# Order of the weight quarters among the first x tiles, and one spreading event in place of two

### Which function is being tuned?

```python
xn = _layernorm(x)                        # x: (4, 2048, 4096)
C_q, C_kv = xn @ Wq_d, xn @ Wkv_d         # 12 and 4 latent columns
scores = (C_q @ W_qk) . C_kv              # 32 heads of width 4, all keys of the sequence
s = softmax(scores / 2) @ (C_kv @ Wv_u) @ Wo + bo
base = xn @ base_W.T                      # 4096 x 4096
h = lora_A(xn) * top-2 gates              # 28 experts of rank 8
g = silu(base + lora_B(h))
out = x + s * g
```

### Which lines change?

The quarters of `la` and `bw0` are issued behind own tiles 0, 5, 13 and 21 instead of 1, 9, 17 and 25. The two spreading events become one: partitions 0 to 63 get the row of the first 512 tokens, partitions 64 to 127 that of the second, mean in one bank and mean square in the next, so that VectorE and ScalarE work on 512 columns instead of 1024. The latent rows are then made chunk by chunk from those halves.

```diff
-    B_STEP, L_STEP, K_STEP = (6, 8), 15, 23
-    for n in range(2):
-        extra_at[B_STEP[n]].append(("b", n, 0))
+    B_STEP, L_STEP, K_STEP = 6, 15, 23
+    extra_at[B_STEP].append(("b", 0, 0))
...
                 x_load(g, kt)
-                if kt % 8 == 1:
-                    i = kt // 8
+                if kt in (0, 5, 13, 21):
+                    i = (kt + 3) // 8
...
             if kind == "b":
                 pair_free(t, e)
-                row_spread(t, (24, 32)[n], 2 * (pair[e] % 3))
+                for b, row in enumerate((24, 32)):
+                    for c in range(2):
+                        rows = slice(64 * c, 64 * c + 64)
+                        mm = t.matmul(pair_bank(e, b)[rows], id_f[:, 64 * c + row:64 * c + row + 1].to_broadcast([128, 64]),
+                                      st_f[:, :], start=True, stop=True, skip_group_check=True)
+                mm.then_inc(p_bc, 1)
...
-                if u == B_STEP[1] + 2:
+                if u == B_STEP + 3:
                     s.wait_ge(v_var, 2)
-                    s.activation(var_f[:, :], var_f[:, :], AF.Ln).then_inc(a_ln, 1)
-                elif u == B_STEP[1] + 4:
+                    s.activation(var_f[:, 0:CH], var_f[:, 0:CH], AF.Ln).then_inc(a_ln, 1)
+                elif u == B_STEP + 5:
                     s.wait_ge(a_ln, 2)
-                    s.activation(var_f[:, :], var_f[:, :], AF.Exp, scale=-0.5).then_inc(a_rstd, 1)
+                    s.activation(var_f[:, 0:CH], var_f[:, 0:CH], AF.Exp, scale=-0.5).then_inc(a_rstd, 1)
...
+        def oth_latent_rows(v):
+            for c in range(2):
+                rows = slice(64 * c, 64 * c + 32)
+                v.scalar_tensor_tensor(h1_f[rows, 0:CH], h1_f[rows, 0:CH], ncs[rows, 0:1], st_f[rows, :], ALU.mult,
+                                       ALU.add).then_inc(v_lat, 1)
+            v.wait_ge(a_rstd, 2)
+            v.wait_ge(a_ck, 4)
+            for c in range(2):
+                rows = slice(64 * c, 64 * c + 32)
+                v.wait_ge(v_lat, 4 + c)
+                v.tensor_tensor(lat_f[:, tok(c)], h1_f[rows, 0:CH], var_f[rows, 0:CH], ALU.mult).then_inc(v_lat, 1)
...
-            if kind == "b" and n == 0:
+            if kind == "b":
                 v.wait_ge(p_bc, 3)
-                v.tensor_copy(h1_f[:, :], bank(2 * (pair[e] % 3), 2)).then_inc(v_mo, 1)
+                v.tensor_copy(h1_f[:, 0:CH], src).then_inc(v_mo, 1)
                 v.wait_ge(v_mo, 1)
-                v.tensor_tensor(var_f[:, :], h1_f[:, :], h1_f[:, :], ALU.mult).then_inc(v_mo, 1)
-            elif kind == "b":
-                v.wait_ge(p_bc, 4)
+                v.tensor_tensor(var_f[:, 0:CH], h1_f[:, 0:CH], h1_f[:, 0:CH], ALU.mult).then_inc(v_mo, 1)
                 v.wait_ge(v_mo, 2)
-                v.scalar_tensor_tensor(var_f[:, :], bank(2 * (pair[e] % 3), 2), EPS, var_f[:, :], ALU.add,
+                v.scalar_tensor_tensor(var_f[:, 0:CH], bank(2 * (pair[e] % 3) + 1), EPS, var_f[:, 0:CH], ALU.add,
                                        ALU.subtract).then_inc(v_var, 1)
```

More of the change, by code:

```diff
@@ L398, in pair_free @@
             elif kind == "b":
-                t.wait_ge(*((v_mo, 1), (v_var, 2))[n])
+                t.wait_ge(v_var, 2)
             elif kind == "q":
@@ L813, in av_out, with latent_rows @@
             v.tensor_copy(tbuf[:, 0:CH], bank(6)).then_inc(v_nd, 1)
-        def latent_rows(v, b, mean, rs):
+        def latent_rows(v):
             for c in range(2):
                 rows = slice(64 * c, 64 * c + 32)
-                v.scalar_tensor_tensor(lat_f[:, tok(c)], mean[rows, tok(c)], ncs[rows, 0:1], st_f[rows, :], ALU.mult,
+                v.scalar_tensor_tensor(lat_f[:, tok(c)], mean_f[rows, tok(c)], ncs[rows, 0:1], st_f[rows, :], ALU.mult,
                                        ALU.add).then_inc(v_lat, 1)
-            v.wait_ge(a_rstd, b + 1)
-            v.wait_ge(v_lat, 3 * b + 2)
-            v.tensor_tensor(lat_f[:, :], lat_f[:, :], rs[0:32, :], ALU.mult).then_inc(v_lat, 1)
+            v.wait_ge(a_rstd, 1)
+            v.wait_ge(v_lat, 2)
+            v.tensor_tensor(lat_f[:, :], lat_f[:, :], rstd[0:32, :], ALU.mult).then_inc(v_lat, 1)
+        def oth_latent_rows(v):
[9 more added lines that the diff above has]
+                v.tensor_tensor(lat_f[:, tok(c)], h1_f[rows, 0:CH], var_f[rows, 0:CH], ALU.mult).then_inc(v_lat, 1)
         def extra_out(v, e):
@@ L921, in prog_vector @@
             v.wait_ge(a_st, 1)
-            latent_rows(v, 0, mean_f, rstd)
+            latent_rows(v)
             g3 = lambda b: b.ap().rearrange("p (t e) -> p t e", t=NT)
@@ L1000, in oth_latents @@
             def oth_latents():
-                latent_rows(v, 1, h1_f, var_f)
-                v.wait_ge(v_lat, 6)
+                oth_latent_rows(v)
+                v.wait_ge(v_lat, 7)
                 for j in range(4):
```

### What does the profiler show before the change?

The page is one execution under the profiler, slowest core; times in us unless marked ns, Lnnn a source line. Parts: engine busy times, 40 slices in busy tenths (PEclk is TensorE's granted clock), DMA queues, the critical chain, the costliest instruction groups (busy, mean ns, idle before and its releaser), DMA issues.

```text
span 851.8 us, 15556 instructions; the slowest of 8 cores (843.4 to 851.8 us)
## 1 busy us (share of the span) xinstructions
PE 792.5 (93%) x5584; PEld 294.9 (35%) x5584; DVE 260.1 (31%) x362; ACT 606.1 (71%) x628; POOL 81.4 (10%) x157
## 2 busy tenths in 40 slices
PE   1988999999999999999999999999999999999894
PEld 0333443333333333333333333333333333334342
DVE  1000359943311112111001323231422222236687
ACT  2444366478888897888988778888878888892231
POOL 4236113000000000000000000000000000000000
PEclk9999999999999999999999999999999999999998
DMA  8999999880787777677888868995432354537898
GB/s 122 160 165 163 163 164 162 149 139 15 139 152 131 125 132 130 125 138 135 150 151 158 154 138 156 179 187 141 127 78 40 77 139 92 114 78 191 222 317 289
DMA packets 40041, 123.26 MB, mean 145 GB/s; under 512 B 4096, under 2 KB 5504, under 8 KB 32288
## 3 DMA queue, kind: packets, MB, share of 16 engines
q0 software_dynamic: 21840, 88.55, 62.3%
q1 hardware_dynamic: 18128, 33.71, 12.2%
HBM read 194.01 MB, written 16.78 MB: 247 GB/s over the span
## 4 chain that ended last, share of the span: by engine, by line
PE 74%; DMA 12%; issue 5%; ACT 4%; DVE 4%; POOL 0%; DVEq 0%; ACTq 0%; SPq 0%; POOLq 0%
PE arena L369 48%; PE arena L479 9%; PE arena L496 8%; DMA xb<-xT_own 5%; ACT pbuf L784 4%; DMA xr<-xT_own 4%; DMA bw<-bwl 3%; PE arena L461 2%; PE arena L444 2%; DVE xb L796 1%; PE arena L506 1%; PE arena L514 1%; DMA outT<-xr 1%; DVE tbuf L870 1%; DVE xr L878 1%
## 5 line engine op out<-in xcount | busy, mean ns | idle before, releaser
L784 ACT ACTIVATE pbuf<-arena 128x1024 bf16<-128x1024 f32 x512 | 490.7, 1024 | 97.0 <-PE arena L479 92.2
L369 PE MATMUL arena<-xb,bwr 128*128 128x512 bf16 x1920 | 473.9, 382 | 10.3 <-DVE fb L801 8.0
L369 PEld LDWEIGHTS arena<-xb,bwr 128*128 128x128 bf16 x1920 | 168.7, 98 | 261.8 <-issue 98.0
L801 DVE TENSOR_TENSOR fb<-arena,rstd 128x512 f16<-128x512 f32 x50 | 34.5, 691 | 273.8 <-PE arena L369 273.8
L479 PE MATMUL arena<-q,ckv 6*128 6x512 bf16 x1024 | 110.3, 384 | 4.4 <-ACT pbuf L784 4.0
L496 PE MATMUL arena<-pbuf,kaug 128*32 128x512 bf16 x1024 | 78.8, 384 | 0.0
L479 PEld LDWEIGHTS arena<-q,ckv 6*128 6x128 bf16 x1024 | 29.8, 91 | 118.6 <-issue 117.0
L699 ACT ACTIVATE xsq<-xb 128x1024 bf16<-128x1024 bf16 x32 | 33.7, 1056 | 41.1 <-DMA xb<-xT_own 38.5
L304 POOL DMA_DIRECT2D bwr<-bwl x28 | 14.8, 530 | 427.6 <-PE arena L369 416.9
L870 DVE SCALAR_TENSOR_TENSOR tbuf<-arena,boh,tbuf 128x512 f32<-128x512 f32 x64 | 45.0, 744 | 18.0 <-PE arena L461 18.0
L727 ACT ACTIVATE xsq<-xst 128x1024 bf16<-128x1024 bf16 x32 | 32.6, 1051 | 20.8 <-PE arena L507 11.5
(11 more groups left out here) (139 smaller groups left out, 426.6 us busy)
## 6 DMA issues: line engine op xcount, KB each, us to landing
wor<-wol POOLq DMA_DIRECT2D x32, 1024.0 KB, 14.1
bwr<-bwl POOLq DMA_DIRECT2D x28, 1088.0 KB, 10.8
xr<-xT_own SPq DMA_DIRECT2D x32, 512.0 KB, 7.7
outT<-xr SPq DMA_DIRECT2D x32, 512.0 KB, 6.5
xb<-xT_own POOLq DMA_DIRECT2D x32, 256.0 KB, 18.0
xst<-xT_oth POOLq DMA_DIRECT2D x32, 256.0 KB, 22.6
xst<-la POOLq DMA_DIRECT2D x4, 504.0 KB, 19.9
bwr<-bwl POOLq DMA_DIRECT2D x6, 256.0 KB, 22.9
```

Source lines behind the costliest of these rows:

```text
L369: return t.matmul(bank(k), w, x, start=(ki == 0), stop=(ki == NKI - 1), skip_group_check=True)
L784: s.activation(pslot(u, half), bank(p, 2), AF.Exp).then_inc(a_exp, 1)
L801: v.tensor_tensor(fslot(mo, c), bank(k), rstd[:, tok(c)], ALU.mult).then_inc(v_f, 1)
```

### How long did it take before?

| | us |
|---|---|
| median of 3 runs (lowest, highest) | 855.39 (853.29, 855.93) |
| the profiled execution's own time | 853.32 |
| its span on the slowest core | 851.8 |
| TensorE busy | 792.5 (93%) |
| ScalarE busy | 606.1 (71%) |
| VectorE busy | 260.1 (31%) |
| TensorE's waits for `bw` quarters in the first stage: sum, times, longest | 17.7, 4, 10.3 |

### What was predicted before the run?

It took TensorE to follow the DMA queue (165 GB/s) while own x loads, and TensorE's chain to bound what follows: 855.4 - 2.1 (weight order) - 3.0 (spreading event) = 850.3 us, 8 chances in 10 between 846.5 and 855.0.

### Did it help?

About level: a run takes 0.42% less time than it did.

The changed kernel takes 850.65 us (median of 15 runs) against 854.27 us for the kernel before on the same chip: ratio 0.9958, 95% interval 0.9947 to 0.9968, so 3.6 us faster. The forecast was 850.3 us from 855.39 us. One run of either kernel far above its others (961.4 and 930.1 us) is left out of the ratio.

What follows compares the result with a forecast made beforehand.

Steps and rivals of the forecast that it cites:

- 2.1 us from the order of the weights: Loading of the core's own x: last weight lands 6.4 us sooner, ten tiles follow, stage ends near 89.3 us, 2.1 gained.
- 3.0 us from the spreading event: Second stretch, two spreading events made one: 1.95 us of products and about 1.1 us of waits gained.
- 1.95 us of that from the products: Spreading event: four 64-row products run two beside each other, taking 1.95 us in all, so 1.95 us is gained.
- The other 1.1 us: Between the two old events TensorE waits for 0.67 us of issue and a 1.03 us exponential; about 1.1 us gained.
- the end of the last wait at 69.9 us: First stage: tile 22 lands behind the last moved weight, at 69.9 us; the weight itself lands at 68.3.
- 19.4 us to the ten tiles: First stage after the last wait: ten tiles take 17.7 us warm, some 19.4 with column sums and some slow clock.
- what follows is TensorE's chain, so this should last to the end: Behind the first stage: TensorE's own chain sets the pace, so the 2.1 us gained there lasts to the kernel's end.

### Why was the prediction right in time and wrong about half of its reason?

Forecast: 850.3 us, 5.1 us under the 855.4 us first measured, made of 2.1 us from the order of the weights and 3.0 us from the spreading event. Measured: 850.65 against 854.27 us, ratio 0.9958 (0.9947 to 0.9968), 3.6 us. Of the 5.1 us forecast 3.6 arrived; that the time still came within 0.4 us of the forecast is luck, as the kernel before, measured again, took 1.1 us less than the time that the forecast started from.

**The main cause of the gain is the single spreading event.** With the event alone and the weights in the old order the kernel took 850.99 us, ratio 0.9963 (0.9951 to 0.9976) to the kernel before. The stretch of the main loop that holds it (from the query event of step 5 to that of step 53) fell from 116.1 to 113.05 us, on every core. The forecast took 1.95 us of that from the products: two spreads of 1.95 us each lay on the chain, and the four half-width products that replace them took 1.94 us together, as it assumed. The Trainium skill ("TensorEngine Tiling (Array Packing)", Overview) gives up to twice the speed where one side of the stationary operand is 64 or less, by two tiles of the array at work together; this trace agrees, with 1.94 us for four products of 64 columns where two of 128 took 1.95. The other 1.1 us were put down to waits for ScalarE, whose two half-width functions now take 0.63 us each in place of 1.06 and 1.10. There the forecast misread a row: it took 0.67 us of issue and a 1.03 us exponential on the chain for TensorE's waiting, but TensorE worked through most of that and waited 0.4 us. With a second wait of 0.4 us at 203 us, also gone after, the waits give 0.8 us. Products and waits make 2.75 of the 3.05 us; where the last 0.3 came from was not looked into, so the closeness of 3.0 to 3.05 is in part luck.

**The first stage ended 2.1 us sooner in the profiled executions; that this is the forecast figure is in part luck.** The median over the cores of the copy of the own statistics went from 88.35 to 86.25 us. The forecast saw that the last weights would come earlier but that ten tiles instead of eight would follow; it was worked out on the slowest core of the kernel before, whose stage ended at 91.5 us. It put the end of the last wait at 69.9 us and gave 19.4 us to the ten tiles, so that the stage would end at 89.3. On the slowest core of the changed kernel that wait ended at 66.2 and the ten tiles took 20.2, to 86.4. The end of the stage also moves from execution to execution by about as much as the gain: in the four profiled executions of kernels with the new order its median was 86.2 to 87.8 us, in the four with the old order 87.05 to 88.85. Over all 32 cores of each the medians are 86.5 and 88.1 us, 1.6 us apart. The same gain can be read at the front: the first tile's products started at 15.1 us in place of 16.9 (medians), since one tile less stood ahead of the first quarter, and the later waits summed to 7.3 us where they had summed to 7.4 (slowest cores).

**The step that failed is "what follows is TensorE's chain, so this should last to the end".** It did not last: with the new order alone the kernel took 855.17 us, ratio 1.0010 (0.9997 to 1.0023), though its first stage ended at 86.15 us. What follows is paced on most cores by the same DMA queue, which ran full at about 163 GB/s from 18 to 156 us in the kernel before as in the changed one. The order takes no bytes away, so the data wanted at the end of that stretch land at almost the same time (the last of the other half's tiles at 160.8 us before, 160.5 with the new order alone), and TensorE only arrives earlier at waits that had been short. In the changed kernel that wait was mostly the one for the own latents, which ScalarE copies only behind its squares of the other half's first four tiles: the copies started at 110.5 us (110.55 before), TensorE waited up to 2.4 us for them, and on four cores the granted clock then fell to 1.2 GHz for some microseconds. On the slowest core the clock was the larger price: its way from the end of the first stage to the first scores took 83.0 us, 4.8 more than the 78.2 us of a core that waits for no data (found with a lightened queue, below). TensorE's waits made only 0.7 us of that (4.4 us on the way in place of 3.7), so by an estimate from these sums some 4 us are work at the lower clock. With the latents copied before those squares, that wait and the clock dips were gone, but the time stayed at 850.54 us: TensorE then waited up to 3.4 us for the next weight block, and for later tiles. Only with 4.2 MB taken out of the queue as well (half of the other half's tiles not loaded) did no wait for data remain; then the way from the end of the first stage to the first scores took 78.1 or 78.2 us on every core of both orders, so that an early end was passed on whole to the first scores. Before the change it took 78.2 to 80.4 us, after it 79.5 to 83.0. That the order gives nothing at the end is shown by its run alone; how the loss divides between the queue's waits and the clock is shown only core by core, as above.

The profile before held what was needed to see this. TensorE's few microseconds of waiting behind the first stage looked like a chain of its own, and on three of the eight cores it was, among them the slowest, which the forecast read (78.2 or 78.3 us, the least that the lightened queue shows; it ends in VectorE's centring). But the DMA share stood above 1.0 up to 156 us, and four cores already waited 0.8 to 1.1 us for the fifth weight block between 152 and 158 us. I read the queue's rate in the first stage and did not carry its account on to its end.

Not settled: what the order would be worth where the queue has room. With half of the other half's tiles not loaded, new and old order took 847.69 and 849.46 us, 1.8 us apart, with intervals that touch (0.9910 to 0.9937 and 0.9927 to 0.9960 of the kernel before). In the profiled executions of these two the first stage ended at the same median, 87.05 us, and the first scores started at 165.25 and 165.2 us, so the profiles show no price at all. Nor was it tried whether the lighter queue alone, with the latents in their old place, lets the gain through.

### What carries over to other kernels?

Where one queue is full over several stages, ask when its last byte that a stage needs lands, and not only when the first stage ends: an order that takes no bytes away shifted TensorE's waits here and left the end of the full stretch almost where it was. To price such a gain, follow it to the first mark behind the full stretch; here two marks, 88.35 to 86.25 and 167.35 to 167.0 us, tell the story. Spreading a row over 64 partitions for each of two chunks, instead of over 128 for both, about halved TensorE's, VectorE's and ScalarE's part of an event on the chain (TensorE 1.94 us in place of twice 1.95), and the gain lasted: the DMA share was 0.01 from 190 to 202 us.

### What was not expected of the hardware?

On the slowest core TensorE did small products and then waited 2.0 us for the latents (from 112 to 116 us it was busy for 2.05 us, and the wait is the rest); the granted clock was 0.92 of full speed in that stretch and 0.50 in the next 8 us; in that execution the four cores that waited 1.8 to 2.4 us there dipped, and the four that waited 0.8 to 1.2 us stayed at 1.00. With the event alone two cores dipped, one at a wait of 2.5 us and one at a wait of 0.7 us, so the length of the wait does not settle it. The clock is thus a second price of arriving early at a wait, and on the slowest core of the changed kernel the larger one. It is not the only thing that held the gain back: with the latents copied first no core's clock fell there, and the time was the same.
